# Rope's sum by accumulating transposes, narrower score tiles for two groups, and weight casts in the transfers

## The diff under test

VectorE's add of rope goes. Each 128x128 block of q and k is transposed twice into the same PSUM block, first the cosine part, then the sine part, which accumulates. The scores of groups 0 and 1 are made in tiles of 32 rows and 32 columns, with two masked copies of q instead of four; the other groups keep 64x64. The transfers of the three integer weights are issued by GpSimd instead of SyncE, after its part of the second pair's low parts, and write floats; ScalarE's cast of `raw` in place goes.

```diff
-            for n, w in enumerate((w_gate, w_up, w_down)):          # SyncE
-                ...
-                sp.dma_start(ffn_i[n], w).then_inc(ffn_in[n], 16)
+        first_wide = 2
+        def q_copies(t):
+            return 4 if t >= first_wide else 2
...
             last.then_inc(x_lo_ready, 1)                            # GpSimd
+            weights_in(0, w_gate)         # pool.dma_start(ffn_f[n], w)
+            pool.wait_ge(first_hi_ready, 2 * k_tok)
+            pool.wait_ge(first_lo_ready, 2 * k_tok)
+            weights_in(1, w_up)
+            for ready in wqkv_hi_ready:
+                pool.wait_ge(ready, 1)
+            pool.wait_ge(wqkv_lo_ready, k_model)
+            weights_in(2, w_down)
...
-                copy(ffn_hi[w][:, piece], ffn_i[w][:, piece])       # ScalarE
-                copy(ffn_f[w][:, piece], ffn_i[w][:, piece]).then_inc(ffn_hi_ready, 1)
+                copy(ffn_hi[w][:, piece], ffn_f[w][:, piece]).then_inc(ffn_hi_ready, 1)
...
-                    masked(qx, ..., head_mask, 4, qx_ready)
+                    masked(qx, ..., head_mask if q_copies(t + 1) == 4 else odd_mask, q_copies(t + 1), qx_ready)
...
-                                        cos_sb..., ALU.mult).then_inc(rope_parts, 1)      # VectorE
-                yield
-                dve.wait_ge(rope_parts, g + 1)
-                nc.vector.tensor_tensor(qk_cos[:, :], qk_cos[:, :], qk_sin[:, :], ALU.add).then_inc(rope_done, 1)
+                                        cos_sb..., ALU.mult).then_inc(rope_done, 1)
...
-                        for c in range(2):                          # TensorE, scores
-                            last = matmul(s_ps[half_side(c), col:col + 2 * seq],
-                                          qx[half_side(c), g, m, :, :]..., kx[half_side(c), g, m, :, :]..., True, True)
+                        for rows in ([half_side(c) for c in range(2)] if q_copies(t) == 4 else [side(c) for c in sides]):
+                            last = matmul(s_ps[rows, col:col + 2 * seq],
+                                          qx[rows, g, m, 0:q_copies(t), :]..., kx[rows, g, m, :, :]..., True, True)
...
-                        last = nc.tensor.transpose(dst[:, g * P:(g + 1) * P], qk_cos[:, part], ident)
+                        nc.tensor.matmul(dst[:, g * P:(g + 1) * P], qk_cos[:, part], ident, start=True, stop=False, is_transpose=True)
+                        last = nc.tensor.matmul(dst[:, g * P:(g + 1) * P], qk_sin[:, part], ident, start=False, stop=True, is_transpose=True)
```

More of the change, by code:

```diff
@@ L70, in vit_layer @@
         ffn_f = [raw[2][:, :], raw[0][:, :], raw[1][:, :]]
-        ffn_i = [a.bitcast(I32) for a in ffn_f]
         wo_f = sb("wo_f", [P, k_model, dim])
@@ L177, in vit_layer @@
         dve_own = sem("dve_own")
-        rope_parts = sem("rope_parts")
         var_ready, roots_ready = sem("var_ready"), sem("roots_ready")
@@ L240, in _ @@
                 sp.dma_start(x_f[:, n % 3, :, :], x[n]).then_inc(x_in[n], 16)
-            for n, w in enumerate((w_gate, w_up, w_down)):
[L243 to L249, removed]
-                sp.dma_start(ffn_i[n], w).then_inc(ffn_in[n], 16)
             for n in range(groups - 1):
@@ L303, in roots, with weights_in @@
                 nc.gpsimd.tensor_tensor(rs_y[:, of], var[:, of], minus_half[:, of], ALU.pow).then_inc(roots_ready, 1)
+            def weights_in(n, w):
+                pool.dma_start(ffn_f[n], w).then_inc(ffn_in[n], 16)
             nc.gpsimd.memset(minus_half[:, :], -0.5).then_inc(minus_half_ready, 1)
@@ L456, in _ @@
                     masked(kx, kT_ps.rearrange("p (n s) -> p n s", s=seq), side_mask, 2, kx_ready)
-                    masked(qx, qT_ps.rearrange("p (n s) -> p n s", s=seq), head_mask, 4, qx_ready)
+                    masked(qx, qT_ps.rearrange("p (n s) -> p n s", s=seq), head_mask if q_copies(t + 1) == 4 else odd_mask, q_copies(t + 1), qx_ready)
                 hidden_tiles(early)
@@ L638, in rope @@
                                         qk_ps.rearrange("p (n d) -> p n d", n=n_rope),
-                                        cos_sb.unsqueeze(1).broadcast_to([P, n_rope, hd]), ALU.mult).then_inc(rope_parts, 1)
-                yield
-                dve.wait_ge(rope_parts, g + 1)
-                nc.vector.tensor_tensor(qk_cos[:, :], qk_cos[:, :], qk_sin[:, :], ALU.add).then_inc(rope_done, 1)
+                                        cos_sb.unsqueeze(1).broadcast_to([P, n_rope, hd]), ALU.mult).then_inc(rope_done, 1)
                 yield
@@ L862, in scores @@
                         col = (m * 2 + g) * 2 * seq
-                        for c in range(2):
-                            last = matmul(s_ps[half_side(c), col:col + 2 * seq],
-                                          qx[half_side(c), g, m, :, :].rearrange("p e s -> p (e s)"),
-                                          kx[half_side(c), g, m, :, :].rearrange("p r s -> p (r s)"), True, True)
+                        for rows in ([half_side(c) for c in range(2)] if q_copies(t) == 4 else [side(c) for c in sides]):
+                            last = matmul(s_ps[rows, col:col + 2 * seq],
+                                          qx[rows, g, m, 0:q_copies(t), :].rearrange("p e s -> p (e s)"),
+                                          kx[rows, g, m, :, :].rearrange("p r s -> p (r s)"), True, True)
                 last.then_inc(s_done, 1)
@@ L907, in projections @@
                     pe.wait_ge(hT_lo_ready, t // 2 + 1)
-                at_least(pe, rope_parts, t)
+                at_least(pe, rope_done, t)
                 at_least(pe, v_saved, t)
```

## The computation

```python
h = patchify(x) @ W + b                        # 768 -> 256
q, k, v = h @ Wq, h @ Wk, h @ Wv               # 32 half heads of 8
q, k = rope(q), rope(k)                        # q0*cos - q1*sin, q0*sin + q1*cos
probs = softmax(q k^T / sqrt(8))               # 16x16, within an image
w = probs[first halves] - lam * probs[second halves]
o = rms_norm(w @ v) * g * (1 - LAMBDA_INIT)
h = layernorm(h + o @ Wo)
# w_gate, w_up, w_down are int32 in -127..127, scaled by 1/127
out = layernorm(h + (silu(h @ w_gate) * (h @ w_up)) @ w_down)
```

## The kernel as it stood

| What | Value |
|---|---|
| time, median of 3 runs | 136.62 us (136.32 to 136.94) |
| the profiled execution: its time, its span | 136.47 us, 134.4 us |
| TensorE busy (matmul) | 122.1 us, 91% of the span |
| VectorE, ScalarE, GpSimd busy | 98.3, 88.7, 78.2 us |
| granted TensorE clock, mean | 0.993 of full speed |
| rope's add on VectorE, `qk_cos<-qk_cos,qk_sin` | 8 times, mean 784 ns |
| cast `raw<-raw` from int32 on ScalarE | 6 times, mean 856 ns |
| masked copies `qx` on ScalarE | 32 times, mean 509 ns |
| transfer of `w_gate`, issue to landing | 9.0 us |
| first rounding of `w_gate` on ScalarE begins | 22.69 us |

### Its profile

The page is one execution under the profiler, slowest core; times in us unless marked ns, Lnnn a source line. Parts: engine busy times, 40 slices in busy tenths (PEclk is TensorE's granted clock), DMA queues, the critical chain, the costliest instruction groups (busy, mean ns, idle before and its releaser), DMA issues.

```text
span 134.4 us, 5241 instructions
## 1 busy us (share of the span) xinstructions
PE 122.1 (91%) x2203; PEld 109.5 (82%) x2203; DVE 98.3 (73%) x245; ACT 88.7 (66%) x221; POOL 78.2 (58%) x86
## 2 busy tenths in 40 slices
PE   6998799999999999999989798999699999999910
PEld 2495699998978999998978687988699999999910
DVE  1497846795999968779998989783845696575582
ACT  0976974699898959599995766778342743727200
POOL 0004692609928769069683282959895746557622
PEclk9999999999999999999999999999999999999997
DMA  4999994000000000000000000000000001102022
GB/s 136 283 375 422 423 419 160 0 5 2 5 7 0 5 5 5 0 5 5 0 5 5 5 0 7 7 0 7 0 5 0 0 0 32 51 0 78 5 83 78
DMA packets 4344, 8.84 MB, mean 66 GB/s; under 512 B 480, under 2 KB 3168, under 8 KB 4320
## 3 DMA queue, kind: packets, MB, share of 16 engines
q1 hardware_dynamic: 3312, 7.57, 15.2%
q10 hardware_dynamic: 1008, 0.92, 2.1%
HBM read 7.43 MB, written 1.05 MB: 63 GB/s over the span
## 4 chain that ended last, share of the span: by engine, by line
PE 54%; DVE 15%; ACT 14%; issue 5%; DMA 4%; POOL 4%; SPq 2%; POOLq 1%; ACTq 0%; DVEq 0%
PE bank L765 48%; DMA raw<-in_wqkv 4%; POOL rs_y L303 2%; ACT qx L340 2%; ACT wx L340 2%; SPq L231 2%; PE bank L940 2%; ACT split_hi L340 2%; DVE sc L715 1%; ACT sc L451 1%; DVE hT_lo L605 1%; PE bank L962 1%; ACT lo_abs L434 1%; DVE qk_cos L642 1%; DVE o_norm L672 1%
## 5 line engine op out<-in xcount | busy, mean ns | idle before, releaser
L261 POOL TENSOR_TENSOR split_lo<-x_f,split_hi 128x256 fp32r<-128x256 f32 x39 | 29.1, 770 | 16.7 <-ACT split_hi L340 16.6
L303 POOL TENSOR_TENSOR rs_y<-var,minus_half 128x17 f32<-128x17 f32 (+2 forms) x10 | 25.4, 2536 | 10.6 <-DVE var L663 8.8
L340 ACT ACTIVATE split_hi<-x_f 128x256 fp32r<-128x256 f32 (+2 forms) x34 | 16.7, 503 | 8.2 <-DVE x_f L514 6.7
L765 PEld LDWEIGHTS bank<-kx,qx 64*64 64x64 f32 x512 | 15.6, 135 | 1.1 <-issue 0.5
L765 PE MATMUL bank<-kx,qx 64*64 64x32 f32 x512 | 16.4, 220 | 0.0
L371 ACT ACTIVATE x_f<-bank 128x256 f32<-128x256 f32 x24 | 9.0, 383 | 9.7 <-PE bank L765 9.7
L514 DVE TENSOR_TENSOR x_f<-x_f,bank 128x256 f32<-128x256 f32 x24 | 9.7, 417 | 6.4 <-ACT x_f L371 6.4
L765 PE MATMUL bank<-h1T_hi,gate_hi 128*128 128x256 f32 x48 | 13.4, 302 | 0.4 <-issue 0.4
L340 ACT ACTIVATE qx<-bank,small_sb 128x256 f32<-128x256 f32 x32 | 12.7, 509 | 0.0
L765 PE MATMUL bank<-h1T_hi,up_hi 128*128 128x256 f32 x48 | 12.5, 283 | 0.0
L765 PE MATMUL bank<-h1T_lo,gate_hi 128*128 128x256 f32 x48 | 12.5, 280 | 0.0
(11 more groups left out here) (108 smaller groups left out, 324.9 us busy)
## 6 DMA issues: line engine op xcount, KB each, us to landing
x_f<-in_x SPq DMA_DIRECT2D x3, 768.0 KB, 7.4
out_tokens<-x_f SPq DMA_DIRECT2D x7, 128.0 KB, 1.8
x_f<-in_x SPq DMA_DIRECT2D x6, 128.0 KB, 4.3
raw<-in_tok_w ACTq DMA_DIRECT2D x6, 128.0 KB, 4.5
raw<-in_wqkv SPq DMA_DIRECT2D x2, 384.0 KB, 5.9
raw<-in_w_gate SPq DMA_DIRECT2D x1, 768.0 KB, 9.0
raw<-in_w_up SPq DMA_DIRECT2D x1, 768.0 KB, 10.3
raw<-in_w_down SPq DMA_DIRECT2D x1, 768.0 KB, 9.9
```

The costliest lines, as they stand in the source:

```text
L261: return nc.gpsimd.tensor_tensor(dst, a, b, ALU.subtract)
L303: nc.gpsimd.tensor_tensor(rs_y[:, of], var[:, of], minus_half[:, of], ALU.pow).then_inc(roots_ready, 1)
L340: return nc.scalar.activation(dst, src, ACT.Copy, **kw)
L765: return nc.tensor.matmul(dst, a, b, start=first, stop=last)
```

## Timing with the edit

The kernel now needs 0.5% less time.

The whole change takes 136.08 us (median of 20 runs, 135.69 to 136.70), the kernel before 136.85 us beside it (median of 20, 136.25 to 137.36). The ratio is 0.995, with a 95% interval of 0.9937 to 0.9963: faster by 0.7 us (0.5 to 0.9). The forecast was 0.3 us slower.

The account below looks back on a forecast made before the run. TensorE's own work was taken to set the pace from about 16 to 64 us, latencies and feed-forward matmuls from about 80 us. Terms 2.2 - 1.6 - 0.3 were summed to +0.3 us: 136.9 us, range 135.2 to 138.9 us.

Parts of the forecast that it names:

- The price of the narrow scores: Scores of groups 0 and 1: 1.3 to 2.5 us a group, for both -1.5 to +0.9 us, likely -0.3.
- cheap narrow scores: Strongest way to a faster time: scores of groups 0 and 1 cheap and more waits gone, 135.5 us.
- Four transposes a group, 2.2 us on the path: TensorE, groups 1 to 6: four more transposes at 0.36 us add about 2.2 us; group 7's hide in step 6.
- The start, 0.5 us back: Group 0: VectorE's 0.89 us add, which TensorE waits for, goes; less its new transposes, 0.5 us saved.
- The wait near 40 us, 0.5 us back: VectorE's add at 38.83 us stands in the chain; TensorE stands still only about 0.5 us there, which goes.
- The wait for the copy of v, 0.59 us back: At 70.5 us TensorE's 0.59 us wait for ScalarE's copy goes, as ScalarE loses 0.86 us casts before it.
- The sum: Whole kernel: 2.2 us added, 1.6 us removed, 0.3 us off for narrow scores, that is +0.3 us.
- The feared late transfer: Strongest slower way: GpSimd issues after 15.7 us, w_gate lands at 24.7 us, ScalarE stops in step -1; about 138.5 us.

## Afterwards

### Why the prediction was wrong

The main cause of the 0.7 us gained is the narrow scores. With the wide ones put back alone, the kernel takes 1.0045 of the time before (137.62 us) where the whole change takes 0.995 of it, so they are worth about 1.3 us (0.0095 of 136.85 us), and in the traces 1.36 us from the first projection to the scores of group 5. What the transposes cost is larger than all that rope's and the casts' relief returns: that kernel, without the narrow scores, is 0.6 us slower than before.

- **The price of the narrow scores**: this step failed. The prediction said that the new scores take 1.3 to 2.5 us a group, "likely -0.3" us for the two. They took 1.44 and 1.22 us instead of 1.99 and 1.98 us, 1.3 us less together (1.22 us each in a second trace). The estimate let the time grow with the columns of a tile; the weighted values, with as many 32x32 tiles and half the columns, take 1.19 us (51.33 to 52.52 in the trace of before), so doubling the columns cost 0.03 us. The Trainium skill, "TensorEngine Tiling (Array Packing)", section "Instruction Overhead", states such a rule: a matmul of 1 column has the same latency as one of 60. The trace agrees: with 16 columns the 64 matmuls took 1.19 us, with 32 columns 1.22 us. The prediction had named cheap narrow scores as its way to a faster time (135.5 us); that way came, for part of the distance.
- **Four transposes a group, 2.2 us on the path**: right in the sum, by two misses that cancel. It was five steps at 0.43 to 0.44 us rather than six at 0.36 us. Those of the last group hid as foreseen: step 6 takes 6.66 us before and after. Rope's part alone measured 0.8 us slower.
- **The start, 0.5 us back**: right. From the first projection to the projections of group 1 it takes 5.21 us (11.26 to 16.47) where it took 5.70 us (10.98 to 16.68).
- **The wait near 40 us, 0.5 us back**: right in size, 0.6 us (from the transposes of the weights to the projection 1.24 us, 39.12 to 40.36, where 0.63 us does without a wait), but the prediction put it down to rope's add alone. The casts alone remove it too and measured 0.8 us faster, and with the narrow scores alone it is gone as well; beside rope's part the casts add nothing in the trace (53.63 against 53.62 us from the first projection to the scores of group 5). Several reliefs of one wait do not add up.
- **The wait for the copy of v, 0.59 us back**: wrong. Step 5 takes 8.39 us from scores to scores before and after (63.54 to 71.93, 63.53 to 71.92). ScalarE's chain there starts with a copy that needs TensorE's output transposes, at 66.27 us before and 66.26 us after, where ScalarE now stands idle for 0.68 us ahead of it; so the spared casts do not move it, and with the casts alone the wait is still 0.58 us. The added transposes hid in it, and it fell to 0.17 us.
- **The sum**: with the measured sizes it is 2.2 - 0.5 - 0.6 - 1.3, that is -0.2 us, and the first traces show -0.29 us from the first projection to the scores of group 5 (52.56 to 52.27 us). The prediction's +0.3 us differs from it by three terms: 1.0 us too little for the narrow scores, 0.6 us for the copy of v that did not come, and 0.1 us too little for the wait near 40 us. The second covers part of the first.
- **What the prediction had no term for**: a gap of TensorE within the weighted values of step 7, behind the branch by which the program picks one of two continuations, where the kernel before loses 0.2, 1.1 and 0.7 us in three traces and the whole change nothing in two. It was small in the one trace that the prediction read. Averaged, the traces differ by 0.24 us up to the scores of group 5 (52.49 and 52.25 us from the first projection) and by 0.56 us up to the output transposes of step 8 (84.68 and 84.12 us); of the 0.32 us between, some 0.27 us come from this gap, part of which a later wait takes in, and the rest from scores of group 6 that took 0.2 us longer in the third trace of before. All kernels with rope's added transposes were without the gap, so rope's part may give back these 0.3 us; that is not shown apart from the scatter of single traces. The interval of the measured 0.7 us begins at 0.5 us.
- **The feared late transfer**: it did not come. The casting transfer of `w_gate`, issued at 15.88 us, took 5.4 us to landing where the prediction reckoned with the old 9.0 us.

### What to carry to other kernels

Price small matmuls from rows with the same tile shape and the same number of instructions before scaling by columns. When several parts of a change each relieve an engine, ask whether they shorten the same wait of the engine that sets the pace: here only the first of them was paid. One trace shows one draw of the gaps that no engine explains; where a difference of half a per cent matters, read two or three.

### What the runs showed of the hardware

The gaps within TensorE's runs of 32x32 tiles for which no engine is named end some 2.4 to 2.8 us after a packet of an instruction queue. In the second trace of before the instruction queue (q8) moved a packet between 83.25 and 83.50 us, and in the whole change between 80.50 and 80.75 us; the queue tables of those two stretches of 0.25 us (queue, kind: packets, MB, share), in this order:

```profile
q8 instruction: 1, 0.02, 23.2%
```

```profile
q8 instruction: 1, 0.02, 35.4%
```

In the second trace of before TensorE resumed at 85.80 us, about 2.4 us after that packet. The packets of the third trace of before (82.75 us, resumed at 85.49), of the casts alone (82.25 us, 84.71), of the narrow scores alone (81.25 us, 83.77) and of narrow scores with casts (82.00 us, 84.80) precede the end of the gap by 2.4 to 2.8 us as well. So do those ahead of the gaps within the first narrow scores: 20.25 us and 22.89 us for the narrow scores alone, 21.25 us and 23.72 us with the casts, 20.25 us and 22.87 us for the whole change without the casts. In the whole change the packet came some 3 us before the weighted values began at 83.78 us, and there was no gap; ahead of its first narrow scores the packet came at 20.25 us in its first trace, where they took 1.44 us, and at 20.00 us in its second, where they took 1.22 us. All five traces of kernels with rope's added transposes lack the gap in step 7; five of the six without them break off after 101 matmuls, for 0.25 to 0.89 us, and the sixth, the first trace of before, loses 0.2 us there. That TensorE runs out of instructions is argued from these times and not shown: many tiny matmuls would use instructions up faster than a packet arrives, and what stands ahead of them would decide whether it comes in time. No run changed the number of instructions alone. The Trainium skill, "Runtime: NRT & Kernel Launch", section "Instruction fetch mechanics", says that an engine's instructions are refilled in blocks of 16 KiB, and that a taken branch whose target is outside the current two-page window forces a fetch before execution goes on. The packets of 0.02 MB agree with the first. The gap in step 7 begins some 3 us behind the branch and not at it, and the gaps near 22 us have no branch near.
